# Weight-sum blocks on GpSimd's queue, first loads reordered, and four smaller moves in a layer of attention and ternary feed-forward

### Which function is being tuned?

```
xn   = layernorm(x)
q    = xn @ w_dq.T @ w_uq.T ;  k, v = split(xn @ w_dkv.T @ w_ukv.T)
attn = softmax(causal(q k^T / sqrt(128))) v @ w_out.T        # 16 heads of 128
bitlinear(a, w): s = 127 / max|a| per row, m = mean|w|       # over all of w
    (round(a s) / s) @ (clip(round(w / m), -1, 1) m)
ffn  = bitlinear(silu(bitlinear(xn, w_gate)) * bitlinear(xn, w_up), w_down)
y    = x + attn + ffn
```

### What does the change do?

The first weight blocks leave the sync queue for GpSimd's queue and number 8 instead of 12; the four blocks fewer there and the four fewer in the query projection go to VectorE and ScalarE in attention. The first three tiles are normalised in their own step instead of one step later. `wdkv` is loaded after the first x tiles and `wring` at the end of the stage. In the query projection the `sring` blocks are spaced over the steps, and two of the four `wukv` parts go earlier, for which `xo` moves by 16 KB. In gate/up the `sgb` sums start four steps later. 18 instead of 8 reads of h stand ahead of the first down weights, and the first two of these are rounded before the 32nd h. In the output, `x` and the attention part are added beforehand, and the last block is computed and stored in two halves.

```diff
-NF, NU, NV, NS = 12, 12, 74, 33
+NF, NU, NV, NS = 8, 8, 82, 34
-V_AFTER = (2, 4, 5, 7, 9, 11, 13, 14, 16, 18)
+V_AFTER = (1, 2, 4, 5, 7, 9, 11, 13, 14, 16, 17)
@@ sync_prog
             e.dma_start(out=xr[:, it % 4, :], in_=xk_d[it * 128:(it + 1) * 128, :]).then_inc(x_in[it % 4], 16)
-            if it % 2 == 0 and it >= 8 and it // 2 - 4 < NF:
-                j = it // 2 - 4
-                if j >= 2:
-                    e.wait_ge(p_f, j - 1)
-                e.dma_start(out=(sfa, sfb)[j % 2][:], in_=scale_blocks[j]).then_inc(f_in[j % 2], 16)
...
         for k in range(NU):
+            e.wait_ge(qp_mm, 2 * (QCD + 2 * k))
...
-        for n in range(8):
+        for n in range(18):
             load_h(n)
-        e.wait_ge(u_mm, FH)
         load_wd(0)
         load_wd(1)
-        for n in range(8, 32):
+        for n in range(18, 32):
             load_h(n)
@@ pool_prog
         for f2 in range(4):
+            e.wait_ge(x_in[f2 // 2 + 1], 16)
             e.dma_start(out=wdkv[:, 4 * f2:4 * f2 + 4, :].rearrange("p f c -> p (f c)"),
-                        in_=wdkv_d[:, 2048 * f2:2048 * f2 + 2048]).then_inc(wk_in, 16)
-
-        for n in range(QCD + FD):
-            if n >= 4:
-                e.wait_ge(qp_mm, 2 * (n - 3))
+                        in_=wdkv_d[:, 2048 * f2:2048 * f2 + 2048]).then_inc(wk_in[f2], 16)
+        for j in range(NF):
+            e.wait_ge(xn_s, 4 * j + 3)
+            if j >= 2:
+                e.wait_ge(p_f, j - 1)
+            e.dma_start(out=(sfa, sfb)[j % 2][:], in_=scale_blocks[j]).then_inc(f_in[j % 2], 16)
+            if j >= NF - 4:
+                n = j - (NF - 4)
+                e.dma_start(out=wring[:, n, :], in_=wdq_d[n]).then_inc(wr_in[n], 16)
+        for n in range(4, QCD + FD):
+            e.wait_ge(qp_mm, 2 * (n - 3))
...
-            if 14 <= n < 14 + KVCD:
-                cc = n - 14
-                if cc == 0:
+            if n in (5, 8, 14, 17):
+                cc = (5, 8, 14, 17).index(n)
+                if cc == 2:
                     e.wait_ge(xqn_s, NQT)
...
-            if n + 2 < NG:
-                e.wait_ge(p_g, n + 1)
-                e.dma_start(out=sgb[:, n % 2, :], in_=scale_blocks[G_FIRST + n + 2]).then_inc(pg_in[n % 2], 16)
+            if 4 <= n < NG + 2:
+                e.wait_ge(p_g, n - 3)
+                e.dma_start(out=sgb[:, n % 2, :], in_=scale_blocks[G_FIRST + n - 2]).then_inc(pg_in[n % 2], 16)
@@ act_prog
-            if i >= 1:
-                j = i - 1
+            if i < 3 or i >= 4:
+                j = i if i < 3 else i - 1
...
-            if i % 2 == 0 and i >= 12 and i // 2 - 6 < NF:
-                k = i // 2 - 6
+            if i % 4 == 0 and i >= 8:
+                k = i // 4 - 2
                 abs_full(k, (sfa, sfb)[k % 2][:], f_in[k % 2], 16 * (k // 2 + 1), p_f)
...
-                if n < NG:
-                    abs_full(G_FIRST + n, sgb[:, n % 2, :], pg_in[n % 2], 16 * (n // 2 + 1), p_g)
+            if 6 <= st < NG + 6:
+                n = st - 6
+                abs_full(G_FIRST + n, sgb[:, n % 2, :], pg_in[n % 2], 16 * (n // 2 + 1), p_g)
...
         for n in range(32):
             hq_float(n)
+            if n in (27, 29):
+                tern_wd((n - 27) // 2, td1i[:, (n - 27) // 2, :])
@@ dve_prog
+        def y_last(half):
+            c = slice(512 * half, 512 * half + 512)
+            e.wait_ge(d2_mm, 4 * (FD - 5) + half + 1)
...
+            e.tensor_tensor(out=hst[:, 3, c], in0=pp[3][:, c], in1=drow[:, c], op=ALU.mult).then_inc(ym_v, 1)
+            e.wait_ge(ym_v, FD + half)
+            e.tensor_tensor(out=hst[:, 3, c], in0=hst[:, 3, c], in1=xos[:, 1, c], op=ALU.add).then_inc(y_v, 1)
@@ pe_prog
+        for half in range(2):
+            for hc in range(FH):
...
+                mm = e.matmul(out=banks[6 + half], lhsT=td2[:, (m - 16) % 6, hc % 16, :],
+                              rhs=hq(hc)[:, half * 512:(half + 1) * 512], start=(hc == 0), stop=(hc == FH - 1))
+            mm.then_inc(d2_mm, 1)
```

More of the change, by code:

```diff
@@ L118, in build_nc @@
     wring = at("wring", [128, 4, D], BF16, 180)
-    xo = at("xo", [128, 2, D], F32, 44)
+    xo = at("xo", [128, 2, D], F32, 60)
     sfa, sfb = at("sfa", [128, D], F32, 152), at("sfb", [128, D], F32, 196)
@@ L174, in build_nc @@
     x_in = tuple(sem("x_in%d" % i) for i in range(4))
-    wk_in, wr_in, wu_c = sem("wk_in"), tuple(sem("wr_in%d" % i) for i in range(4)), sem("wu_c")
+    wk_in, wr_in, wu_c = tuple(sem("wk_in%d" % i) for i in range(4)), tuple(sem("wr_in%d" % i) for i in range(4)), sem("wu_c")
     bq_v, bn_v, ll_s, ls_s, nb_v, xn_s = (sem("bq_v"), sem("bn_v"), sem("ll_s"), sem("ls_s"),
@@ L205, in build_nc @@
     xo_in, ao_in = (sem("xo_in0"), sem("xo_in1")), (sem("ao_in0"), sem("ao_in1"))
-    y_o = tuple(sem("y_o%d" % i) for i in range(4))
+    y_o, y_l = tuple(sem("y_o%d" % i) for i in range(4)), sem("y_l")
     scale_blocks = [w[k] for w in (wg_d, wu_d, wd_d) for k in range(FH)]
@@ L288, in load_wd @@
         def load_wd(m):
+            if m == 0:
+                e.wait_ge(u_mm, FH)
             if m >= 2:
@@ L327, in sync_prog @@
             load_y(oc)
+        e.wait_ge(y_v, FD + 1)
+        e.dma_start(out=y_d[128 * (FD - 1):128 * FD, 512:1024], in_=hst[:, 3, 512:1024]).then_inc(y_l, 16)
         for s in range(4):
             e.wait_ge(y_o[s], 64)
+        e.wait_ge(y_l, 16)
     def pool_prog(e):
         for f2 in range(4):
+            e.wait_ge(x_in[f2 // 2 + 1], 16)
             e.dma_start(out=wdkv[:, 4 * f2:4 * f2 + 4, :].rearrange("p f c -> p (f c)"),
-                        in_=wdkv_d[:, 2048 * f2:2048 * f2 + 2048]).then_inc(wk_in, 16)
-        for n in range(QCD + FD):
-            if n >= 4:
-                e.wait_ge(qp_mm, 2 * (n - 3))
+                        in_=wdkv_d[:, 2048 * f2:2048 * f2 + 2048]).then_inc(wk_in[f2], 16)
[9 more added lines that the diff above has]
+            e.wait_ge(qp_mm, 2 * (n - 3))
             if n < QCD:
@@ L379, in pool_prog @@
                             ).then_inc(wo_in[oc % 6], 16)
-        for oc in range(FD):
+        for oc in range(FD - 1):
             e.wait_ge(y_v, oc + 1)
             e.dma_start(out=y_d[oc * 128:(oc + 1) * 128, :], in_=hst[:, oc % 4, :]).then_inc(y_o[oc % 4], 16)
+        e.wait_ge(y_v, FD)
+        e.dma_start(out=y_d[128 * (FD - 1):128 * FD, 0:512], in_=hst[:, 3, 0:512]).then_inc(y_o[3], 16)
         for s in range(4):
             e.wait_ge(y_o[s], 64)
+        e.wait_ge(y_l, 16)
     def act_prog(e):
@@ L452, in act_prog @@
         e.wait_ge(pv_mm, NKC * HN)
-        for st in range(FH + 2):
+        for st in range(FH + 4):
             if 2 <= st < FH:
@@ L462, in act_prog @@
                              ).then_inc(ut_s, 1)
-            if st >= 2:
+            if 2 <= st < FH + 2:
                 n = st - 2
@@ L483, in act_prog @@
                 e.wait_ge(d1_mm, b - 1)
-            tern_wd(b, td1i[:, b % 2, :])
+                tern_wd(b, td1i[:, b % 2, :])
             hq_float(32 + 2 * b)
@@ L508, in dve_prog @@
                 e.bn_aggr(out=mv[:, i, :], in_=bst[:, i % 2, :, :].rearrange("p c s -> p (c s)")).then_inc(bn_v, 1)
-            if 1 <= i <= NKC:
-                j = i - 1
+            if i < 3 or 4 <= i <= NKC:
+                j = i if i < 3 else i - 1
                 e.wait_ge(ls_s, j + 1)
@@ L739, in clip_wd, with clip1 @@
             e.tensor_scalar(out=out, in0=src, scalar1=-1.0, scalar2=1.0, op0=ALU.max, op1=ALU.min).then_inc(dq_v, 1)
+        def clip1(b):
+            clip_wd(b, td1[:, b % 2, :, :, :].rearrange("p f o c -> p (f o c)"), td1i[:, b % 2, :])
         def clip2(m):
@@ L785, in dve_prog, with y_pre @@
             hq_round(2 * oc + 1)
+            if oc >= 14:
+                clip1(oc - 14)
         for b in range(16):
-            clip_wd(b, td1[:, b % 2, :, :, :].rearrange("p f o c -> p (f o c)"), td1i[:, b % 2, :])
+            if b >= 2:
+                clip1(b)
             hq_round(32 + 2 * b)
             hq_round(33 + 2 * b)
+        def y_pre(oc):
+            e.wait_ge(xo_in[oc % 2], 16 * (oc // 2 + 1))
+            e.wait_ge(ao_in[oc % 2], 16 * (oc // 2 + 1))
+            e.tensor_tensor(out=xos[:, oc % 2, :], in0=xos[:, oc % 2, :], in1=aoi[:, oc % 2, :], op=ALU.add
+                            ).then_inc(yx_v, 1)
         def y_scale(oc):
@@ L801, in y_add @@
             e.wait_ge(ym_v, oc + 1)
-            e.wait_ge(xo_in[oc % 2], 16 * (oc // 2 + 1))
+            e.wait_ge(yx_v, oc + 1)
             e.tensor_tensor(out=hst[:, oc % 4, :], in0=hst[:, oc % 4, :], in1=xos[:, oc % 2, :], op=ALU.add
[L804 to L807, removed]
                             ).then_inc(y_v, 1)
+        def y_last(half):
+            c = slice(512 * half, 512 * half + 512)
+            e.wait_ge(d2_mm, 4 * (FD - 5) + half + 1)
+            if half == 0:
+                e.wait_ge(y_o[3], 48)
+                e.wait_ge(yx_v, FD)
```

(30 more changed lines are left out.)

### Where does the old version spend its time?

The page is one execution under the profiler, slowest core; times in us unless marked ns, Lnnn a source line. Parts: engine busy times, 40 slices in busy tenths (PEclk is TensorE's granted clock), DMA queues, the critical chain, the costliest instruction groups (busy, mean ns, idle before and its releaser), DMA issues.

```text
span 2622.9 us, 41449 instructions; the slowest of 8 cores (2606.0 to 2622.9 us)
## 1 busy us (share of the span) xinstructions
PE 2347.0 (89%) x14556; PEld 1219.0 (46%) x14556; DVE 1225.1 (47%) x1648; ACT 1184.0 (45%) x1356; POOL 157.3 (6%) x287
## 2 busy tenths in 40 slices
PE   3555499589999999998999999999999989999998
PEld 2222245236766777643444444444444434444443
DVE  5333336127777777735444444444443554432221
ACT  3333334205776777636545454545452235533230
POOL 0000001100000000000000000000000100000000
PEclk9876699799999999999999999999999999999999
DMA  9432427974887777399777777777782778885551
GB/s 241 161 129 112 177 85 188 251 167 132 240 235 241 237 237 224 119 295 332 272 258 270 272 266 263 266 271 264 257 276 103 208 234 299 294 303 196 198 203 64
DMA packets 114852, 579.48 MB, mean 221 GB/s; under 512 B 12898, under 2 KB 12898, under 8 KB 73058
## 3 DMA queue, kind: packets, MB, share of 16 engines
q1 hardware_dynamic: 74930, 400.65, 45.0%
q0 software_dynamic: 39728, 176.18, 23.0%
HBM read 553.71 MB, written 50.33 MB: 230 GB/s over the span
## 4 chain that ended last, share of the span: by engine, by line
PE 79%; DMA 10%; DVE 5%; issue 3%; ACT 3%; another core or an unknown queue 1%; SPq 0%; DVEq 0%; POOL 0%; ACTq 0%; POOLq 0%
PE pp L1032 32%; PE pp L1090 13%; PE pp L880 6%; DMA xr<-xk 5%; PE pp L1080 4%; PE pp L911 4%; PE pp L915 4%; PE pp L975 4%; PE pp L852 3%; PE pp L949 3%; PE pp L1045 3%; DMA wring<-wuqt 2%; DVE bst L505 1%; DMA sgb<-wdt 1%; ACT xntb L409 1%
## 5 line engine op out<-in xcount | busy, mean ns | idle before, releaser
L1032 PE MATMUL pp<-xqfm,tw 128*128 128x512 bf16 x4096 | 886.4, 380 | 7.7 <-DVE gs L701 7.7
L1032 PEld LDWEIGHTS pp<-xqfm,tw 128*128 128x128 bf16 x4096 | 401.1, 98 | 492.1 <-issue 10.6
L446 ACT ACTIVATE ptile<-pp 128x512 bf16<-128x512 f32 (+3 forms) x576 | 313.5, 561 | 218.1 <-PE pp L946 133.5
L708 DVE TENSOR_TENSOR hst<-pp,gs 128x1024 f32<-128x1024 f32 x64 | 78.4, 1225 | 348.8 <-PE pp L1032 342.0
L975 PE MATMUL pp<-vg,ptile 128*128 128x129 bf16 x2112 | 213.4, 220 | 8.3 <-DVE onrm L616 7.9
L839 PE MATMUL pp<-identb,xntb 128*128 128x128 bf16 x576 | 50.2, 256 | 168.6 <-ACT xntb L409 168.6
L458 ACT ACTIVATE twi<-gst,thr 128x2048 int16<-128x2048 f32 x62 | 124.0, 2001 | 154.9 <-PE pp L1032 144.6
L466 ACT ACTIVATE gs<-gs 128x1024 f32<-128x1024 f32 x64 | 67.6, 1056 | 279.7 <-DVE gs L701 279.6
L477 ACT ACTIVATE td2i<-dst,thr 128x2048 int16<-128x2048 f32 x48 | 96.0, 2002 | 203.6 <-PE pp L1090 160.5
L975 PEld LDWEIGHTS pp<-vg,ptile 128*128 128x128 bf16 x2112 | 151.2, 98 | 72.1 <-issue 15.5
L1090 PE MATMUL pp<-hqa,td 128*128 128x512 bf16 x816 | 178.1, 379 | 1.8 <-DVE hst L798 1.8
(11 more groups left out here) (157 smaller groups left out, 2803.7 us busy)
## 6 DMA issues: line engine op xcount, KB each, us to landing
gst<-wgt SPq DMA_DIRECT2D x64, 1024.0 KB, 8.0
ust<-wut SPq DMA_DIRECT2D x64, 1024.0 KB, 11.9
dst<-wdt SPq DMA_DIRECT2D x64, 1024.0 KB, 6.1
sgb<-wdt POOLq DMA_DIRECT2D x61, 1024.0 KB, 14.0
svr<-wgt SPq DMA_DIRECT2D x80, 512.0 KB, 5.8
xr<-xk SPq DMA_DIRECT2D x36, 1024.0 KB, 9.3
svr<-wut SPq DMA_DIRECT2D x68, 512.0 KB, 4.8
hs<-hst POOLq DMA_DIRECT2D x64, 512.0 KB, 9.1
```

The source lines that it names most:

```text
L446: e.activation(out=ptile[:, n % 4, q0:512], in_=banks[3 + n % 3][:, q0:512], func=AF.Exp, scale=SCALE, bias=EXPB).then_inc(ex_s, 1)
L1032: mm = e.matmul(out=banks[b0 + half], lhsT=tw[:, n % 3, gu, fc, :], rhs=xqfm[:, fc, half * 512:(half + 1) * 512], start=(fc == 0), stop=(f ...
```

### How fast was the old version?

| what | before |
|---|---|
| median of 3 executions | 2622.2 us |
| the profiled execution's own time | 2624.41 us |
| its span on the slowest core | 2622.9 us |
| spans of the eight cores | 2606.0 to 2622.9 us |
| busy share of TensorE, VectorE, ScalarE | 89%, 47%, 45% |
| DMA share and rate, 0 to 65 us | 0.94, 244 GB/s |
| DMA share, four stretches of 65 or 66 us from 65 to 328 us | 0.47, 0.33, 0.28, 0.44 |
| granted TensorE clock in the same four stretches | 0.81, 0.73, 0.70, 0.69 |
| end of the last matmul | 2610.2 us |

### What was predicted before the run?

The prediction took engines, or nearly, to set the first stage's pitch once x loads were freed, above about 205 us of DMA. Savings of 140, 25, 12 and 5 less 2 gave 180 us: 2440 us, between 2395 and 2490.

### Did it help?

The kernel now needs 7.8% less time.

| | before | after |
|---|---|---|
| median | 2622.4 us | 2420.4 us |
| lowest to highest | 2622.2 to 2630.0 us | 2418.7 to 2422.4 us |
| span of the profiled execution, slowest core | 2622.9 us | 2419.3 us |
| spans of the eight cores | 2606.0 to 2622.9 us | 2397.5 to 2419.3 us |
| granted TensorE clock, mean of that core | 0.960 | 0.992 |

The ratio of after to before is 0.9223, 95% interval 0.9205 to 0.9241: 202 us less. The profile after is of core 4, where that of before is of core 1; so the stages are compared on core 4 of both (span 2620.5 us before). A stage begins with the first start of its first matmul, as the view of single lines gives it.

What follows compares the result with a forecast made beforehand.

Steps and rivals of the forecast that it cites:

- The main cause: First stage: x loads queue behind weight-sum waits, 12.0 us a tile; without them 5 to 5.5, saving 140 us.
- the queue of their own: First stage: moving the weight-sum blocks to GpSimd's queue frees the x loads; part of the 140 us.
- The order of the first loads: Start of first stage: the first x tiles get the DMA alone; part of the 140 us, no separate size.
- The clock: First stage: TensorE waits and its clock falls; mentioned without a size of its own.
- The bound on it by bandwidth: First stage: some 50 MB at 244 GB/s take about 205 us; engines set the pitch, or nearly.
- The query projection: Query projection: 38.6 us of waits for wuqt go with late, crowded loads; 25 us counted back.
- The term with the wrong sign: Attention: sixteen more half-block sums on VectorE cost TensorE 2 us at most.
- The small terms: Gate/up start and first down weights: 12 us of 7.7 and 7.8 us waits; halved last output: 5 us.
- The end: After the last matmul: the halved last output shortens the 12.7 us there by 5.

### Why was the prediction right, and where it was not?

The forecast was 2440 us, 182 less than before; the change gave 202.

**The main cause was named rightly.** The forecast said that the first stage, up to the query projection, was held by x loads that stood behind a wait for a weight-sum in the same queue, at 12.0 us a tile, and that without it the pitch would be 5 to 5.5. Measured: the tiles come every 5.0 to 5.3 us, and the stage is 144.9 us shorter on core 4, the slowest after the change, where 140 was forecast. The awaited sum came only after the statistics of the newest x tile, so three of the four x buffers stood empty at each wait. The cause is shown by a run: with only the twelve blocks moved to GpSimd's queue, at the same spacing and with all other loads as before, the query projection starts 124 us earlier and the kernel takes 0.9516 of its time. Before, the sync queue spent 221.9 us waiting for sums; in that run it spent none, while GpSimd's queue spent 120.8 us in the same wait with no x load behind it.

The Trainium skill, "DMA: Bandwidth & Descriptors", section "Issuing engines are not separate DMA queues", states that issuing DMAs from several engines only saves the sequencer's time for starting them, usually small. The runs here do not bear it out as a bound on the gain: one such issue took 0.33 us, and the move gave 124 us, because a wait stood in the sequencer's order. The same page of the Trainium skill says in "Anatomy of one DMA — SWDGE (gpsimd) path" that a semaphore wait is done on the issuing sequencer before dispatch, and the waits in front of the blocks agree: 221.9 us on the sync queue before, 120.8 us on GpSimd's with the blocks moved there.

**One step was too coarse: the queue of their own was taken for the cure.** With the eight blocks put back on the sync queue, wait and all, the kernel took 2425.7 and 2427.1 us and the first stage was 1.6 us longer, and the sync queue waited for no sum. What this run shares with the changed kernel is the spacing: a block every four tiles instead of two puts the awaited sum three steps in the past. So the change undid the hold-up twice over: the other queue does it alone for 124 of 144 us, and the spacing does without the other queue, though it was tried only together with the eight blocks and the new first loads. The order of the first loads, which the forecast counted among the causes, moves the first transpose from 21 to 16 us and alone leaves the time as it was within the interval (ratio 0.9976, 0.9944 to 1.0008): of the head start of 5 us some 4 are left when the query projection starts, and the wait for sums stays (223.0 us).

**The clock is part of the gain, and was only mentioned.** On core 4 the granted clock was a mean of 0.82 and 0.73 in the two stretches between 65 and 197 us before, when TensorE was busy for little more than half the time, and 1.00 and 0.97 after. The clock itself has two levels, 1.2 and 2.4 GHz; these are means over both. The Trainium skill, "TensorE: Matmul & The Clock Gate", Part 1, says that idleness is the slow state and activity releases it, and these four figures agree. What the clock was worth is read from TensorE's busy time with the same matmuls, in the first stage and in the query projection on core 4, before and then after (bounds of the stretch, its length, busy us by engine, granted clock, DMA share, GB/s):

```profile
0.00:366.70 366.70, 191.26 (x1153) 103.41 (x1153) 143.06 (x293) 131.42 (x170) 4.59 (x12) 0.81 0.47 155
366.70:591.50 224.80, 185.59 (x897) 84.51 (x898) 74.15 (x112) 56.30 (x40) 26.00 (x39) 0.91 0.78 187
```

```profile
0.00:221.80 221.80, 168.15 (x1152) 92.42 (x1153) 143.11 (x293) 123.41 (x162) 8.87 (x20) 0.99 0.76 238
221.80:417.90 196.10, 178.09 (x896) 83.01 (x897) 74.21 (x112) 48.34 (x32) 25.97 (x39) 0.96 0.77 174
```

Of the 144.9 us of the first stage 23.1 are matmuls that ran faster and 121.8 are idle time of TensorE that is gone. The slow matmuls lay in the way: in the chain of waits before, on core 1 (start us, duration us, what), the sum of a weight block (`sfa`) that let the sync queue go on came behind a projection of 16 matmuls, which took 5.38 us there (granted clock 0.61 between 225 and 235 us) and 3.47 us at 336 us (1.00 between 330 and 345):

```profile
229.02 5.38 PE pp L852 x16
...
234.97 2.00 ACT sfa L395 x2
...
336.44 3.47 PE pp L852 x16
```

The forecast took the pitch from a stretch at full clock, where two tiles took 9.77 us, which is why its size came out.

**The bound on it by bandwidth was right in kind.** The forecast put some 50 MB at 244 GB/s, 205 us, under the stage, and let the engines set the pitch, or nearly. After, 238 GB/s over 221.8 us are 53 MB; between 65 and 131 us the rate was 275 GB/s, so 244 was no ceiling. In that stretch TensorE was busy for 94% of the time, in the next for 83%, and there an x load of 10 to 13 us stands in every round of the chain beside the statistics and the normalisation: not an engine alone but the way round the ring of buffers sets the pitch. These are the two stretches of the changed kernel on core 4 (bounds, length, busy us by engine, then granted clock, DMA share, GB/s):

```profile
65.00:131.00 66.00, 61.93 (x448) 34.14 (x448) 50.72 (x104) 44.79 (x60) 2.12 (x4) 1.00 0.85 275
131.00:197.00 66.00, 54.65 (x385) 29.52 (x384) 49.61 (x103) 42.42 (x57) 3.21 (x6) 0.97 0.76 250
```

With only the twelve blocks moved to the other queue, DMA shares of 0.90 and 0.92 stand in the same stretches, and the stage is 20 us longer than in the changed kernel; how much of this is the four blocks was not separated.

**The query projection: 25 forecast, 28.7 measured, in part by luck.** The forecast counted waits for wuqt, the weights of the second half of this stage. They fell from 37.2 to 8.1 us, but 7.9 us of waits for wdqt, the weights of its first half, came in their place, which the forecast did not see; on core 4 they are absent when the parts of wukv, the weights of the keys and values, are loaded late as before. So waits alone gave 21.2 us of idle time, less than forecast, and the other 7.5 us are the same matmuls at a higher clock (0.96 instead of 0.91), which the sum had left out. Without the spacing of the weight-sum blocks the stage is 16 us longer on the mean of the cores, with the wukv parts late again 4.

**The term with the wrong sign was attention.** The forecast saw only sixteen more half-block sums on VectorE in this stage, one for each head, and charged 2 us; the stage became 10.6 us shorter. The list also moved its last place from behind the last evacuation of a head to one before it, and that sum of 1.2 us had stood just ahead of the normalisation for which TensorE waits. With this one place put back, attention took 542.5 us instead of 531.1, and the wait for the normalisation came back with 7.9 us at 13 heads. These 11.4 us are more than the whole difference, so the sixteen added sums cost next to nothing.

**The small terms.** Gate and up gave 8.2 us and the step from the output to the down projection 7.0, together 15.2 where 12 were forecast. In gate and up the wait that came from sums waiting for their blocks is gone. In front of the down projection the first two blocks are now rounded in time, but TensorE still waits 1.9 us for the last output evacuation, and the earlier wait for such an evacuation stayed at about 6 us. The end became 4.1 us shorter, 5 forecast: after the last matmul two VectorE operations of 0.69 us are left where there were three of 1.22 to 1.23 us. The down projection gave 2.3 us back, 1.5 of it a longer wait for the first scaled output on this core. These were read from the traces and not run alone.

**The sum.** 140 + 25 + 12 + 5 - 2 were forecast; 144.9 + 28.7 + 15.2 + 4.1 + 10.6 - 2.3 were measured. Of the 21 us between them, 12.6 are attention.

### What carries over to other kernels?

A queue is a program: a wait in it holds back everything behind it. When a load in a shared queue waits for work done, ask what that work itself waits for; if it is the newest load of the same queue, the ring of buffers drains at every round; by the order of the program more buffers would not help, which was not run. Either give that load a queue where nothing urgent follows, or put so much distance between it and the work it waits for that the wait is already over. And where a side job is interleaved with an engine's main work, look at its last place before a hand-over: here one such place was worth 11.4 us, and sixteen more sums elsewhere next to nothing.

### What did the runs show of the hardware?

In the profiled execution after the change the granted clock was 1.00 on all eight cores from 960 to 1820 us, in gate and up, where TensorE was busy nearly all the time; 32 matmuls of 512 columns took 6.91 us in the query projection, 216 ns each. A stage can gain twice, by the wait that goes and by the clock that then stays up: here 121.8 and 23.1 us in the first stage. The share of the 16 DMA engines says little by itself: in the kernel with only the blocks moved a share of 0.92 carried 287 GB/s (131 to 197 us, core 4), and in the query projection before a share of 1.02 carried 239 GB/s (490 to 520 us, core 1).
